# Two graph layers on one core: tile rows 8 apart, x in runs of 4 KB, six quarters converted earlier

## The edit

Let a tile's row in a partition quad go in steps of 8 instead of 4. The loads of x then take 8 consecutive rows (4 KB) per run instead of 4 (2 KB); the word transposes read every second word, and the adjacency rows of a load lie 8 apart. The stores of the output keep runs of 4 rows. `FIRST_AFTER` goes from four entries to six, so that the four quarters of tile 0 and two quarters of tile 1 are converted between the groups of the preparation, from group 4 on; the last transpose of tile 0 moves into the preparation as well. TensorE's second group of x waits for the first words alone.

```diff
+    RUN = 2 * BYTES
-    x_quarters = x.rearrange("(a s b w c) f -> s a w b (c f)", a=NQ, s=QUARTERS, b=NB // QUARTERS, w=QUAD, c=BYTES)
-    out_groups = out.rearrange("(a g w c) f -> g a w c f", a=NQ, w=QUAD, c=BYTES)
+    x_quarters = x.rearrange("(a s b w c) f -> s a w b (c f)", a=NQ, s=QUARTERS, b=NBLK // QUARTERS // RUN, w=QUAD, c=RUN)
+    out_halves = out.rearrange("(a g w h c) f -> g h a w c f", a=NQ, w=QUAD, h=2, c=BYTES)
+    out_groups = [out_halves[g // 2, g % 2] for g in range(GROUPS)]
...
-        FIRST_AFTER = [10, 12, 14, 16]
+        FIRST_AFTER = [4, 6, 8, 10, 12, 14]
...
         def load_first_words(eng, a):
-            eng.dma_start(x_all[QUAD * a:QUAD * (a + 1), 0:BYTES, :].rearrange("p c f -> p (c f)"),
+            eng.dma_start(x_all[QUAD * a:QUAD * (a + 1), 0:RUN, :].rearrange("p c f -> p (c f)"),
                           x_quarters[0, a][:, 0, :]).then_inc(s_xfirst, 16)
...
                 if j in FIRST_AFTER:
-                    convert(0, FIRST_AFTER.index(j))
+                    convert(FIRST_AFTER.index(j) // NQ, FIRST_AFTER.index(j) % NQ)
...
-                if on(t + 1, 0):
+                if on(t + 1, 0) and t > 0:
                     convert(t + 1, 0)
                     convert(t + 1, 1)
...
             def transpose_x(j):
-                if j == 0:
+                if j < RUN // BYTES:
                     pe.wait_ge(s_xfirst, 16 * NQ)
...
-                src = edges[:, r // 2, r % 2, :].bitcast(u32).rearrange("p (b w) -> p b w", b=NB)
+                src = edges[:, r // 2, r % 2, :].bitcast(u32).rearrange("p (g q h) -> p g h q", q=QUAD, h=2)
                 dst = edgesT[:, t % 2, :].rearrange("p (b r i) -> p r b i", b=NB, r=NQ)
-                dve.transpose(dst[:, r], src).then_inc(s_tr, 1)
+                dve.transpose(dst[:, r].rearrange("p (g h) i -> p g h i", h=2), src).then_inc(s_tr, 1)
...
-                if j - 1 in FIRST_AFTER:
+                if j - 1 in FIRST_AFTER[0:NQ]:
                     transpose(0, FIRST_AFTER.index(j - 1))
-            transpose(0, NQ - 1)
...
                 pool.iota(chunk[QUAD * a:QUAD * (a + 1), :], pattern=[[0, 1]], base=a,
-                          channel_multiplier=NQ * BYTES).then_inc(s_chunk, 1)
+                          channel_multiplier=NQ * RUN).then_inc(s_chunk, 1)
...
-                first_row = JQ * r + P * (t // GROUP) + t % GROUP
+                first_row = JQ * r + QUAD * RUN * (t // RUN) + t % RUN
```

More of the change, by code:

```diff
@@ L419, in load_x @@
             first = 1 if s == 0 else 0
-            eng.dma_start(x_all[QUAD * a:QUAD * (a + 1), QBLK * s + BYTES * first:QBLK * (s + 1), :]
-                          .rearrange("p (b c) f -> p b (c f)", c=BYTES), x_quarters[s, a][:, first:, :])\
+            eng.dma_start(x_all[QUAD * a:QUAD * (a + 1), QBLK * s + RUN * first:QBLK * (s + 1), :]
+                          .rearrange("p (b c) f -> p b (c f)", c=RUN), x_quarters[s, a][:, first:, :])\
                 .then_inc(landed, 16)
@@ L425, in store_last_rows @@
             j = GROUPS - 1
-            eng.dma_start(out_groups[loads[j], a, :, GROUP - 1, :],
+            eng.dma_start(out_groups[loads[j]][a, :, GROUP - 1, :],
                           y_out[QUAD * a:QUAD * (a + 1), j % 4, GROUP - 1, :]).then_inc(s_outl, 16)
@@ L491, in store_rows @@
                 for a in range(NQ):
-                    sp.dma_start(out_groups[loads[j], a], y_out[QUAD * a:QUAD * (a + 1), j % 4, :, :])\
+                    sp.dma_start(out_groups[loads[j]][a], y_out[QUAD * a:QUAD * (a + 1), j % 4, :, :])\
                         .then_inc(s_outst[j % 4], 16)
@@ L512, in _ @@
             for a in range(NQ):
-                sp.dma_start(out_groups[loads[j], a, :, 0:GROUP - 1, :],
+                sp.dma_start(out_groups[loads[j]][a, :, 0:GROUP - 1, :],
                              y_out[QUAD * a:QUAD * (a + 1), j % 4, 0:GROUP - 1, :]).then_inc(s_outl, 16)
```

## The computation

```python
# layer 0: mean over neighbours, joined with x itself
a = adj.astype(x.dtype)
x1 = a @ x / jnp.sum(a, axis=1, keepdims=True)
x = _layernorm(x + jnp.concatenate([x1, x], axis=1) @ weight + bias)
# layer 1: attention over the neighbours
h = jnp.einsum('ni,oi->no', x, W)
e = (h @ a1)[:, None] + (h @ a2)[None, :]
e = jnp.where(adj == 0, -jnp.inf, e)
x = _layernorm(x + jax.nn.softmax(e, axis=1) @ h)
```

## Baseline

| | us |
| --- | --- |
| median of 3 runs | 1033.99 |
| lowest, highest | 1033.49, 1035.21 |
| profiled execution, its own time | 1036.87 |
| its span in the profile | 1035.4 |
| TensorE (PE) busy | 997.3 |
| VectorE (DVE) busy | 697.5 |
| ScalarE (ACT) busy | 607.5 |

### Profiler output for the unedited kernel

One profiled execution on the slowest core, in us unless ns is written; L12 is line 12 of the kernel. 1 busy time (PEld: TensorE's weight loads), 2 busy tenths in 40 slices (PEclk: granted clock), 3 DMA queues, 4 the chain that ended last, 5 costly groups with the idle time before them and its releaser, 6 DMA issues.

```text
span 1035.4 us, 22096 instructions
## 1 busy us (share of the span) xinstructions
PE 997.3 (96%) x8783; PEld 871.8 (84%) x8783; DVE 697.5 (67%) x1654; ACT 607.5 (59%) x618; POOL 280.5 (27%) x275
## 2 busy tenths in 40 slices
PE   6899989999998999999999999999999999999996
PEld 5788868888887888888888888888888888888885
DVE  2677778887886877778667665655554765665564
ACT  2898889879788887887768676757430000000000
POOL 4244535333434544443323322232000000000000
PEclk8999989999999999999999999999999999999998
DMA  9999999999999999999999999999331112222101
GB/s 272 320 420 421 420 422 420 421 420 421 421 420 418 419 416 421 417 419 418 380 382 344 369 335 346 331 332 315 128 108 43 48 60 77 87 88 88 32 24 33
DMA packets 51418, 302.23 MB, mean 292 GB/s; under 512 B 6640, under 2 KB 8176, under 8 KB 18288
## 3 DMA queue, kind: packets, MB, share of 16 engines
q0 software_dynamic: 37344, 270.03, 66.1%
q1 hardware_dynamic: 13136, 29.99, 8.6%
q10 hardware_dynamic: 832, 0.75, 0.3%
HBM read 286.95 MB, written 13.80 MB: 290 GB/s over the span
## 4 chain that ended last, share of the span: by engine, by line
PE 65%; DMA 23%; ACT 6%; issue 3%; DVE 1%; POOL 0%; ACTq 0%; DVEq 0%
PE ps_agg L386 35%; PE ps_part L386 23%; DMA adj_in<-in_adj_dram,chunk 22%; ACT edges L578 5%; PE ps_y L386 4%; DMA x_all<-in_x_dram 1%; PE ps_h L761 1%; PE ps_h L699 1%; ACT parts L570 0%; POOL adj_in L1372 0%; PE ps_x1T L754 0%; DVE partial L906 0%; DVE edgesT L937 0%; PE ps_y L699 0%; DVE packed L952 0%
## 5 line engine op out<-in xcount | busy, mean ns | idle before, releaser
L386 PE MATMUL ps_agg<-parts,edgesT 128*128 128x257 f16 (+1 forms) x5248 | 605.5, 274 | 17.9 <-DVE edgesT L937 17.4
L386 PEld LDWEIGHTS ps_agg<-parts,edgesT 128*128 128x128 fp8e4 x5248 | 513.3, 98 | 97.3 <-DVE edgesT L937 21.2
L578 ACT ACTIVATE edges<-adj_in 128x2048 fp8e4<-128x2048 int32 x256 | 480.6, 1904 | 58.2 <-DMA adj_in<-in_adj_dram,chunk 55.0
L1372 POOL DMA_INDIRECT adj_in<-in_adj_dram,chunk x256 | 275.5, 1076 | 442.9 <-ACT edges L578 431.7
L937 DVE STREAM_TRANSPOSE edgesT<-edges 128x512 uint32<-128x512 uint32 x256 | 167.6, 690 | 68.4 <-ACT edges L578 66.1
L386 PE MATMUL ps_part<-parts,edgesT 128*128 128x258 f16 x1664 | 194.7, 273 | 0.0
L386 PEld LDWEIGHTS ps_part<-parts,edgesT 128*128 128x128 fp8e4 x1664 | 162.6, 98 | 22.8
L644 ACT ACTIVATE std<-mean_var,eps 128x1 f32<-128x1 f32 x64 | 18.9, 295 | 234.1 <-DVE mean_var L1195 234.1
L952 DVE SCALAR_TENSOR_TENSOR packed<-edgesT,packed 128x2048 uint32<-128x2048 uint32 x48 | 110.0, 2291 | 0.7
L386 PE MATMUL ps_part<-parts,packed 128*128 128x258 f16 x780 | 90.2, 273 | 0.0
L386 PEld LDWEIGHTS ps_part<-parts,packed 128*128 128x128 fp8e4 x780 | 76.2, 98 | 11.0
(11 more groups left out here) (119 smaller groups left out, 657.0 us busy)
## 6 DMA issues: line engine op xcount, KB each, us to landing
adj_in<-partial_sums SPq DMA_DIRECT2D x16, 258.0 KB, 6.1
adj_in<-in_adj_dram,chunk POOLq DMA_INDIRECT x256
out_dram<-edges SPq DMA_DIRECT2D x60, 64.0 KB, 3.3
partial_sums<-partial SPq DMA_DIRECT2D x13, 258.0 KB
adj_in<-packed_adj SPq DMA_DIRECT2D x3, 832.0 KB, 5.5
packed_adj<-packed SPq DMA_DIRECT2D x2, 1024.0 KB
x_all<-in_x_dram POOLq DMA_DIRECT2D x6, 256.0 KB, 7.8
x_all<-in_x_dram SPq DMA_DIRECT2D x6, 256.0 KB, 21.1
```

What stands on the lines that cost most here:

```text
L386: done = eng.matmul(bank[:, 0:cols], rows[:, n // BYTES, n % BYTES, :], moving[:, n, :], start=(n == first), stop=(n == last))
L578: act.activation(edges[:, r // 2, r % 2, :], adj_in[:, m % SLOTS, :], ACT.Copy, scale=EDGE[t % GROUP], saturate=False).then_inc(s_conv, 1)
L1372: pool.indirect_dma_start(adj_in[:, m % SLOTS, :], None, adj_chunks, bass.IndirectOffsetOnAxis(chunk[:, 0:1], 0), element_offset=first_row ...
```

## A guess before measuring

The flow of adjacency data was taken to set the early time, with transfers and conversions leading until TensorE's takeover at 376.47 us. Gains of 5.5+2.5 = 8.0 us gave 1026 us, 8 in 10 between 1019 and 1034.

## Measured

Run time stayed within half a per cent, down by 0.4%.

| | before | after |
| --- | --- | --- |
| median, us | 1034.17 (7 runs) | 1030.08 (7 runs) |
| lowest, highest | 1033.49, 1035.21 | 1029.70, 1031.69 |
| ratio, 95% interval | | 0.996, 0.995 to 0.9969 |
| span of the profiled execution | 1035.4 | 1028.1 |
| its own time | 1036.87 | 1029.70 |

The kernel became faster by 1034.17 - 1030.08 = 4.1 us. The two profiled executions lie 7.3 us apart, so 3.2 us of what the traces show is not in the medians.

The account below looks back on a forecast made before the run.

Parts of the forecast that it names:

- an earlier stream moves the end by the same amount: Transfers and conversions lead until TensorE takes over at 376.47 us; an earlier stream moves takeover and end equally, 8.0 us.
- The first term: From 26 to 60 us, converting from group 4 instead of 10 frees input slots sooner: 5.5 of 6.2 us recovered.
- The second term: In the first 26 us, 4 KB runs of x and an earlier second group of x recover 2.5 of 9.0 us.
- The rival, slower word transposes: Stride of two makes a transpose 1.25 us, not 0.70; VectorE bounds 60 to 200 us, end near 1042; slower: 0.15.
- the adjacency traffic gains no cost: In the loads of adjacency rows, the change was said to add nothing to the traffic; no time was counted for it.

## Afterwards

### Why the prediction held in its direction and was twice too large

**What made the kernel faster.** The six slots of the input buffer are freed sooner, so the DMA that brings the adjacency rows no longer runs dry early on. With the six conversions moved alone, in the old layout, the kernel took 1031.53 us against 1034.72, 3.2 us, where the whole change brought 4.1 (1034.17 to 1030.08) and, in a second comparison, 3.1 (1034.45 to 1031.34); the stretch from 26 to 60 us moved 415 GB/s, where the kernel before moved 344 in one trace and 368 in another. When the conversions were moved and only the loads were held back, the gain vanished: 1037.03 us against 1034.45 of the kernel before, though TensorE began its first tile at 44.38 us, as early as with the conversions moved alone (44.12). Over eight traces, of the kernels before and after and of these variants, the span follows the megabytes moved by 60 us: 18.82 MB give 1035.4 us, twice, and 21.64 MB give 1028.1.

**That an earlier stream moves the end by the same amount** held. TensorE's last takeover moved from 376.47 to 369.31 us, and the 659 us behind it did not change. The takeover does not fall on the same tile in every trace (it came at 309.59 us in a trace with the conversions moved alone and at 392.71 in a second trace of the whole change), so times of it compare only where the tile is the same. One thing the step left out: it had the chain with transfers and conversions until then, but in both traces of the whole change it runs through TensorE's first five tiles, from 42.79 to 85 us in the first.

**The first term, 5.5 us won by converting earlier out of 6.2 us that the DMA lost between 26 and 60 us, was too large: 3.2 us were measured** (3.0 in a second comparison, 1034.45 to 1031.43). The first conversion did come 9.6 us sooner (31.93 to 22.29 us in traces in which x landed at 11.72 and 11.52 us), where 9.5 had been forecast. The mechanism was right and the size was off, for the most part because it was taken from one trace of an execution slower than usual: it took 1036.87 us where the median is 1034.17. There the first quarter of x released TensorE at 13.48 us, the DMA lost 6.2 us in the stretch, and nearly all of it was counted. In a second trace of the same kernel x came at 11.72 us, the rate was 368 GB/s, and the loss 34.00 x (1 - 368/420) = 4.2 us. With 415 GB/s after the move, 0.4 us of it remain, so 3.8 us were to be had, less 0.2 in the first 26 us (268 against 271 GB/s): 3.6. The profiled execution's own time beside the median would have warned of this.

**The second term, 2.5 us for shorter loads of x and an earlier second group of the preparation, was wrong as a term of the time: no gain was measured for it.** The new layout without the earlier conversions took 1034.37 us against 1034.72, ratio 0.9999 (0.9989 to 1.0009), though three of its ten executions were faster than any of the 23 of the kernel before on that chip; on another chip, the whole change took 1031.34 us and the conversions alone 1031.43. The runs of 4 KB do move more bytes: from 14 to 26 us, 347, 353 and 355 GB/s in three traces with them, 311 to 323 in five without, some 0.4 MB or 0.9 us. But x did not land sooner in every trace for it: at 10.95 us, by 11.41 and at 14.08 us with the new layout, at 11.5 to 13.5 in five traces with the old. Nor did an early x bring an early conversion where the conversions stand from group 4 on: in the trace of the whole change in which x had landed by 11.41 us, the first conversion waited 3.69 us for its adjacency rows and began at 22.25 us, against 22.08 where x came at 14.08. And the bytes gained early meet TensorE next: in both traces of the whole change its first tile's 64 matmuls took 8.96 us (mean granted clock from 42 to 52 us 0.83), ScalarE waited 2.3 us for TensorE behind them, and GpSimd waited 5.38 us for ScalarE before a load, where with the conversions alone it was 7.32 us (clock 1.00), 0.7 and 3.74 us. From 48 to 60 us the DMA moved 410 and 379 GB/s there, and 418 with the conversions alone. These waits are read from the traces; a kernel that takes them away was not run. Whether the layout is worth a few tenths of a us beside the conversions stays open.

**The rival, slower word transposes,** did not come. A transpose took 691 ns after and 690 before, 692 with the layout alone, where the prediction had priced this rival at 1250 ns. The Trainium skill, "SBUF — State Buffer", section "Door 1: The DMA port swizzle", says that the buffer is read in lines of 16 bytes and that two accesses to a line are enough for full rate. A stride of 8 bytes leaves two words per line; the trace agrees, with 691 ns.

**That the adjacency traffic gains no cost** held as well: with rows of a load 256 KB apart, not 128, the stretch from 60 to 200 us moved 420 GB/s before and after. The Trainium skill, "DMA: Bandwidth & Descriptors", section "Latency and other measured facts", has copies between tensors in HBM move 207 GB/s in each direction at a row pitch of 512 KiB, 164 at 2 MiB and 103 at 4 MiB. No run here goes to such a pitch.

### What to carry to other kernels

When a transfer is what a stage waits for, count the megabytes that it has moved at a fixed early time in two traces; here that number told the end to within about 1 us, and the start of the first matmuls did not (44.55 us before and 44.12 with the conversions alone, for ends at 1033.5 and 1029.9). It holds while the transfer leads: between the two traces of the whole change, where TensorE's first tiles had become the last link, the first tile began at 42.79 and 44.71 us and the ends, 1028.1 and 1030.0, lie as far apart. A buffer that is full early is freed by its consumer, so placing the first consumers ahead of other work can be worth more than faster transfers behind them. Before a loss in one trace is taken as the size of a gain, set the profiled execution's own time beside the median, and take a second trace if they differ by as much as the gain that is hoped for.

### What the runs showed of the hardware that was not expected

The same loads of x, issued in the same order, landed up to 3 us apart, though the last of them was issued between 5.1 and 6.6 us in all these traces: the first quarter of x released TensorE at 13.48 and 11.72 us in two traces of the kernel before, and in two of the whole change at 14.08 us and by 11.41. What made them early or late was not found.

The granted clock of TensorE in the first 26 us did not decide the end. With the conversions alone, its mean there was 1.00 of full speed in one trace and 0.87 in another, and the spans were 1029.9 and 1030.1 us. Later it may count: in the fastest trace of all, the whole change with 1028.1 us, the first tile's 64 matmuls took 8.96 us at a mean granted clock of 0.83 from 42 to 52 us, and they stand on the chain that ended last; with the conversions alone they took 7.32 at 1.00. Whether those 1.6 us could be won was not tested.
